# A four-layer graph network in float32: the bias rows of layers 0 and 2 added by DVE, and layer 0's own rows turned into the sums instead of multiplied by the identity

## What was changed

The bias row is copied to 64 columns of the PSUM tile SIDE at the start of layers 0 and 2, and DVE adds it to the scaled block with one more operation over 128x1792 values, in place. The bias product, the tables for it, the degree turns, ScalarE's copy of the degree columns and the semaphores of all these are gone; the weight products start their PSUM tiles themselves. ScalarE's squares of layer 0 wait for the addition (`u_made`). In layer 0 the own rows are brought into the sums with a transposition (`is_transpose=True`) against the full identity; layer 1 keeps its product.

```diff
--- before.py
+++ after.py
@@ -265,7 +265,7 @@
         gam = sb("gam", [P, D])
         bet = sb("bet", [P, D])
         eps1 = sb("eps1", [P, 1])
-        bias2 = sb("bias2", [D, D])
+        bias2 = GB[1][:, 512:640]
         lneps = sb("lneps", [P, 1])
         relid = sb("relid", [P, 1])
         halves = sb("halves", [P, 2])
@@ -304,7 +304,6 @@
         HIDDEN, ATTRIBUTE = TP[1], OP[2]
         MESSAGE = OP[1:3]
         MADE = {1: [OP[0], TP[0]], 3: OP[0:3]}
-        deg_turned_t, bias_rows = hm_off[0:D, :], HT[0:D, 0:W]
         BR0, BR2, BRL2 = (brows[:, P * i:P * (i + 1)] for i in range(3))
         BRE = brows[:, 3 * P:]
         MASKED = [C[i // 2][:, (i % 2) * GW:(i % 2 + 1) * GW] for i in range(4)]
@@ -404,10 +403,7 @@
         order_seen = sem("order_seen")
         rows_in = sem("rows_in")
         rows_turned = sem("rows_turned")
-        deg_ready = signal("deg_ready", {"node0": 4, "node2": 4})
-        deg_in = sem("deg_in")
-        deg_turned = sem("deg_turned")
-        deg_kept = sem("deg_kept")
+        u_made = signal("u_made", {"node0": 4})
         counts_in = sem("counts_in")
         starts_ready = sem("starts_ready")
         window_dst_in = sem("window_dst_in")
@@ -596,8 +592,8 @@
             for a in range(2):
                 weight(WR[a * D:(a + 1) * D, :].rearrange("d (r o) -> d r o", r=RP), RW[a * RP:(a + 1) * RP].rearrange("r d o -> d r o"))
             weight(bdM[0:R, :], REmb)
-            weight(bias2[0:32, :], b0.unsqueeze(0).broadcast_to([32, D]))
-            weight(bias2[32:64, :], bL2.unsqueeze(0).broadcast_to([32, D]))
+            for a, frm in ((0, b0), (D, bL2)):
+                weight(bias2[:, a:a + D], frm.unsqueeze(0).broadcast_to([P, D]))
             weight(gam[:, :], gamma.unsqueeze(0).broadcast_to([P, D]))
             weight(bet[:, :], beta.unsqueeze(0).broadcast_to([P, D]))
             weight(eps1[:, :], eps_gin.broadcast_to([P, 1]))
@@ -1165,7 +1161,10 @@
                     to = AGG[q % 2][:, c * P:(c + 1) * P]
                     if n < 2:
                         lo = (2 * g + pair) * P
-                        nc.tensor.matmul(to, H[s][:, lo:lo + P], (ident if n == 0 else ident_eps)[:, 0:P], start=True, stop=False)
+                        if n == 0:
+                            nc.tensor.matmul(to, H[s][:, lo:lo + P], ident[:, :], start=True, stop=False, is_transpose=True)
+                        else:
+                            nc.tensor.matmul(to, H[s][:, lo:lo + P], ident_eps[:, 0:P], start=True, stop=False)
                     for w in range(2):
                         t = 2 * pair + w
                         ins = nc.tensor.matmul(to[w * D:(w + 1) * D, :], WIN[s % 2][:, (g * GW4 + t) * D:(g * GW4 + t + 1) * D],
@@ -1174,17 +1173,14 @@
 
             def scaled_products(n, k, s, i, q):
 
-                node, at = f"node{n}", 32 if n else 0
+                node = f"node{n}"
                 pe.wait_ge(z_turned.sem, z_turned.value(node, k, 4 * s + q + 1))
                 if q == 0:
-                    pe.wait_ge(deg_ready.sem, deg_ready.value(node, k, s + 1))
                     if i is None or i > 0:
                         pe.wait_ge(op_taken.sem, op_taken.value(node, k, s))
                 lo, width = QUARTERS[q]
-                nc.tensor.matmul(RES[:, lo:lo + width], ET[at:at + NI, (s % 2) * P:(s % 2 + 1) * P],
-                                 bias_rows[at:at + NI, lo:lo + width], start=True, stop=False)
                 for c in range(lo, lo + width, P):
-                    ins = nc.tensor.matmul(RES[:, c:c + P], TT[:, c:c + P], (bdL2 if n else bd0)[:, :], start=False, stop=c + P == lo + width)
+                    ins = nc.tensor.matmul(RES[:, c:c + P], TT[:, c:c + P], (bdL2 if n else bd0)[:, :], start=True, stop=True)
                 ins.then_inc(op_made.sem, 1)
 
             def scaled_block(n):
@@ -1308,19 +1304,6 @@
                 adds = [(add_rows, 0, 0)] if n == 1 else []
 
                 def together():
-                    if n == 0:
-                        pe.wait_ge(deg_in, 1)
-                        for b in range(NBLK):
-                            if b == NBLK // 2:
-
-                                pe.wait_ge(deg_kept, 1)
-                            at = b % (NBLK // 2) * P
-                            ins = nc.tensor.transpose(RES[0:D, at:at + P], C[0][:, b * D:(b + 1) * D], ident[:, :])
-                            if b % (NBLK // 2) == NBLK // 2 - 1:
-                                ins.then_inc(deg_turned, 1)
-                        pe.wait_ge(deg_kept, 2)
-                    elif n == 2:
-                        pe.wait_ge(deg_in, 2)
                     if n == 1:
                         rotate(pe, [(attribute_turns, 0, 0), (mlp_block, AHEAD, 0), (message_tiles, 0, 0)])
                     else:
@@ -1502,11 +1485,6 @@
                 act.wait_ge(message_taken.sem, message_taken.value("edge1", k, 2 * s + 2))
                 act.sem_inc(messages_made.sem, 1)
 
-            def degrees(n):
-                def part(k, s, i):
-                    nc.scalar.activation(ET[0:D, (s % 2) * P:(s % 2 + 1) * P], deg_turned_t[:, bass.ds((k * 4 + s) * P, P)], ACT.Copy).then_inc(deg_ready.sem, 1)
-                return part, AHEAD, 0
-
             def z_turns(n, q):
                 node = f"node{n}"
                 lo, width = QUARTERS[q]
@@ -1547,7 +1525,7 @@
                 return part, AHEAD, 0
 
             def u_squares(k, s, i):
-                act.wait_ge(op_taken.sem, op_taken.value("node0", k, s + 1))
+                act.wait_ge(u_made.sem, u_made.value("node0", k, s + 1))
                 nc.scalar.activation(H[s][:, :], hidden_rows(s)[:, :], ACT.Square).then_inc(usquared.sem, 1)
 
             def norm_parts(n, nth=1):
@@ -1580,7 +1558,7 @@
                 first, second, third = (window_loads(n, g) for g in ACT_GROUPS)
                 if n == 0:
                     square, root = ((part, AHEAD + 2, 0) for part, _, _ in norm_parts(0))
-                    return [degrees(0), t[0], square, (u_squares, AHEAD + 1, 0), root, t[1], (lengths, AHEAD + 1, 0), first, t[2], second,
+                    return [t[0], square, (u_squares, AHEAD + 1, 0), root, t[1], (lengths, AHEAD + 1, 0), first, t[2], second,
                             t[3], third]
                 if n == 1:
                     h, r = [hiddens(q) for q in range(4)], [results(1, q) for q in range(4)]
@@ -1589,7 +1567,7 @@
                             r[2], h[3], root2, r[3], third, (message_tiles, 0, 0)]
                 if n == 2:
                     square, root = norm_parts(2)
-                    return [degrees(2), t[0], first, t[1], square, second, t[2], root, third, t[3]]
+                    return [t[0], first, t[1], square, second, t[2], root, third, t[3]]
                 h, r = [h_turns(q) for q in range(4)], [results(3, nth) for nth in range(8)]
                 return [h[0], h[1], t[0], first, h[2], h[3], t[1], r[0], second, t[2], r[1], r[2], t[3], r[3], third, *r[4:]]
 
@@ -1609,10 +1587,6 @@
 
             def act_layer(n):
                 def together():
-                    if n == 0:
-                        for half in range(2):
-                            act.wait_ge(deg_turned, half + 1)
-                            nc.scalar.activation(deg_turned_t[:, half * W:(half + 1) * W], RES[0:D, :], ACT.Copy).then_inc(deg_kept, 1)
                     rotate(act, together_parts(n))
 
                 def apart():
@@ -2132,7 +2106,11 @@
                     dve.wait_ge(op_made.sem, op_made.value(node, k, 4 * s + 4))
                     step(v.tensor_tensor(rows(hidden_rows(s)), rows(RES), spread(nodes(rdeg if n else dinv, b), NI), ALU.mult))
                     dve.sem_inc(op_taken.sem, 1)
-                return part, AHEAD + 1, 1
+                    u = hidden_rows(s)
+                    step(v.tensor_tensor(rows(u), rows(u), SIDE[:, 384:448].unsqueeze(1).broadcast_to([P, NI, D]), ALU.add))
+                    if n == 0:
+                        dve.sem_inc(u_made.sem, 1)
+                return part, AHEAD + 1, 2
 
             def bend(k, s, i):
                 rows_in_place(1, k, s, i)
@@ -2245,17 +2223,9 @@
 
                 def together():
 
-                    if n == 0:
-                        by_block = C[0].rearrange("p (b t) -> p b t", t=D)
-                        for at, table in ((0, dinv), (32, rdeg)):
-                            step(v.reciprocal(by_block[:, :, at:at + NI], table.rearrange("p (b i) -> p b i", i=NI)))
+                    step(v.tensor_copy(SIDE[:, 0:P], iota[:, :]))
                     if n in (0, 2):
-                        at = slice(16 * n, 16 * n + NI)
-                        step(v.tensor_tensor(bias_rows[at, :].rearrange("r (w f) -> r w f", f=D),
-                                             ident[at, at].unsqueeze(2).broadcast_to([NI, NI, D]),
-                                             bias2[at, :].unsqueeze(1).broadcast_to([NI, NI, D]), ALU.mult))
```

(3 more changed lines are left out.)

## The program it belongs to

```python
# N = 100000 nodes, D = 64, 50000 edges sorted by dst; layer 0: GCN, 1: GIN, 2: mean, 3: relations
h = maximum(layernorm(x), 0);  x = x + layer0(h, W0, b0)
h = maximum(layernorm(x), 0);  x = x + layer1(h, ...)
h = maximum(layernorm(x), 0);  x = x + layer2(h, WL2, bL2)
h = maximum(layernorm(x), 0);  x = x + layer3(h, ...)

# layer 0 (the loops make a node's own row part of its sum)
h = x @ W
deg = segment_sum(ones, d, N);  deg_inv_sqrt = deg ** (-0.5)
norm = deg_inv_sqrt[s] * deg_inv_sqrt[d]
u = segment_sum(h[s] * norm[:, None], d, N) + b
return proj(expmap0(u, C), C)          # a factor per row, from the row's length

# layer 2
msg_sum = segment_sum(feature[src], dst, N)
deg = segment_sum(ones, dst, N)
return (msg_sum / maximum(deg, 1.0)[:, None]) @ W.T + b
```

## Baseline

| | |
|---|---|
| median of 3 runs | 5535.25 us (5525.1 to 5545.1) |
| the profiled execution | 5526.44 us, span 5524.8 us |
| busy share of the span: TensorE, DVE, GpSimd, ScalarE | 67%, 69%, 42%, 21% |
| granted TensorE clock, mean | 0.829 |
| DMA queues: largest, next | 40.9%, 6.1% of 16 engines |

### One profiled run, no edit

The page is one execution under the profiler, slowest core; times in us unless marked ns, Lnnn a source line. Parts: engine busy times, 40 slices in busy tenths (PEclk is TensorE's granted clock), DMA queues, the critical chain, the costliest instruction groups (busy, mean ns, idle before and its releaser), DMA issues.

```text
span 5524.8 us, 72957 instructions
## 1 busy us (share of the span) xinstructions
PE 3701.1 (67%) x20059; PEld 2148.8 (39%) x20059; DVE 3821.6 (69%) x3882; ACT 1146.0 (21%) x1912; POOL 2327.2 (42%) x2400
## 2 busy tenths in 40 slices
PE   0000004998997676776775488876999999947777
PEld 0000002555554344444453255542333333336666
DVE  3433363767667277677677487776999999957777
ACT  0111000323223132232232121121111111113333
POOL 2777505544420733333310677606666666500000
PEclk9999996656556788888886566668999999979999
DMA  7321297777763454454442577742222222258886
GB/s 128 67 54 33 36 297 156 175 176 192 172 166 126 118 152 127 127 154 135 126 145 70 145 210 215 212 154 72 61 57 64 54 63 55 52 132 208 219 206 175
DMA packets 1358266, 730.00 MB, mean 132 GB/s; under 512 B 1267945, under 2 KB 1272288, under 8 KB 1357844
## 3 DMA queue, kind: packets, MB, share of 16 engines
q1 hardware_dynamic: 1088884, 612.41, 40.9%
q0 software_dynamic: 75664, 71.40, 6.1%
q10 hardware_dynamic: 193536, 44.13, 4.1%
HBM read 456.40 MB, written 279.74 MB: 133 GB/s over the span
## 4 chain that ended last, share of the span: by engine, by line
PE 34%; DVE 25%; issue 16%; POOL 9%; DMA 5%; SPq 4%; ACT 3%; ACTq 2%; DVEq 1%; POOLq 0%
DVE C L2315 9%; PE PS L1171 8%; POOL degree_d L861 7%; PE PS L1168 6%; PE PS L1187 5%; PE PS L1184 5%; DVE X L2143 3%; DMA messages_d<-GR 2%; POOL GR L869 2%; PE PS L1207 2%; PE PS L1370 2%; DVE PS L2152 2%; ACTq L1575 2%; DVE A L2168 2%; DVE A L2133 1%
## 5 line engine op out<-in xcount | busy, mean ns | idle before, releaser
L869 POOL DMA_INDIRECT GR<-h_odd,ix x1176 | 1138.9, 968 | 1264.3 <-issue 697.7
L869 POOL DMA_INDIRECT GR<-h_even,ix x784 | 767.2, 979 | 969.6 <-DVEq L2103 731.5
L2315 DVE SCALAR_TENSOR_TENSOR C<-X,relcol,PS 128x896 f32<-128x896 f32 x896 | 962.6, 1142 | 61.5 <-PE PS L1370 29.7
L1370 PE MATMUL PS<-C,WR 128*64 128x512 f32 x3584 | 862.0, 606 | 18.8 <-DVE C L2315 17.2
L2113 DVE TENSOR_TENSOR A<-PS,local 128x512 f32<-128x512 f32 x784 | 528.4, 690 | 378.4 <-PE PS L1171 245.6
L1519 ACT ACTIVATE TT<-PS 128x512 f32<-128x512 f32 x448 | 243.7, 544 | 1256.8 <-PE PS L1171 1046.1
L861 POOL DMA_INDIRECT degree_d<-GR,wx x392 | 400.4, 1021 | 198.8 <-issue 119.2
L1828 DVE TENSOR_REDUCE st<-H 128x14 f32<-128x896 f32 x280 | 290.7, 1080 | 279.6 <-ACT H L1407 272.6
L1171 PE MATMUL PS<-A 128*64 128x128 f32 x3136 | 370.8, 353 | 154.3 <-DMA A<-messages_d 84.5
L1370 PEld LDWEIGHTS PS<-C,WR 128*64 128x64 f32 x3584 | 213.1, 136 | 541.6 <-DVE C L2315 394.6
L1171 PE MATMUL PS<-A,WIN 128*64 128x128 f32 x3136 | 363.9, 346 | 82.3 <-DVE A L2113 68.8
(11 more groups left out here) (253 smaller groups left out, 5563.1 us busy)
## 6 DMA issues: line engine op xcount, KB each, us to landing
x_stream<-X SPq DMA_DIRECT2D x84, 896.0 KB, 3.9
X<-x_stream SPq DMA_DIRECT2D x84, 896.0 KB
X<-in_x SPq DMA_DIRECT2D x81, 896.0 KB
h_even<-H SPq DMA_DIRECT2D x56, 896.0 KB, 6.9
messages_d<-GR SPq DMA_DIRECT2D x112, 448.0 KB, 7.0
h_odd<-H SPq DMA_DIRECT2D x56, 896.0 KB, 5.7
H<-h_odd SPq DMA_DIRECT2D x56, 896.0 KB
A<-messages_d SPq DMA_DIRECT2D x896, 32.0 KB
```

Of the source, the lines that this page charges most:

```text
L869: pool.indirect_dma_start(G[s][:, j * D:(j + 1) * D], None, SOURCE[phase], bass.IndirectOffsetOnAxis(ap=ix[s][:, j:j + 1], axis=0)).then_i ...
L1370: ins = nc.tensor.matmul(to[half * D:(half + 1) * D, :], weights, mask[:, lo:lo + SPLIT], start=r == 0, stop=r == RP - 1 + side)
L2315: v.scalar_tensor_tensor(out=to, in0=kinds, scalar=relcol[:, r:r + 1], in1=(TPS, TPD)[side][:, 0:CW], op0=ALU.is_equal, op1=ALU.mult).then ...
```

## On the chip

The kernel now needs 1.7% less time.

| | before | after |
|---|---|---|
| median | 5530.18 us (4 runs) | 5437.89 us (4 runs, 5433.08 to 5441.69) |
| ratio of after to before | | 0.9834, 95% interval 0.9818 to 0.985 |
| span of the profiled execution | 5524.8 us | 5439.9 us |
| busy TensorE, DVE | 3701.1, 3821.6 us | 3274.1, 3918.4 us |

The account below looks back on a forecast made before the run. It took DVE to bound both layers after the change: -115 us in layer 0 and -8 in layer 2, together -123, cut to -115 for DMA. Predicted 5420 us, range 5375 to 5475 us.

Parts of the forecast that it names:

- DVE's gaps in layer 0: Layer 0, per block: 2.5 us of waits and gaps beside DVE's 21.8 + 2.0, giving 26.3 us, -115 us over 28.
- The start of layer 0: Start of layer 0: the degree turns there lie beside gathers, so removing them gains nothing.
- Layer 2: Layer 2 blocks: DVE 17.1 + 2.0 us, gap shrinking from 3.7 to about 2.5, 21.6 us a block, -8 us.
- TensorE's terms: TensorE per block: bias products 6.3 us less, layer 0's turns 5.4 less; falls to 15.9 in layer 0, 11.9 in layer 2.
- The other side: DVE-TensorE handshake keeps its gaps, 56 additions lie in the path whole: 5648 us; slower by over 0.3% given 0.04.
- DMA, named as a brake: DMA, busy 0.77 in layer 0 already, holds back some of the -123 us, leaving say -115 us.

Follow-up runs that it names:

- the turns alone: Kernel before, with only layer 0's own rows entering by transposition instead of identity product, bias products kept: 5491.08 us, ratio 0.9939.
- The bias part alone: Whole change, but layer 0's own rows enter by the product with the identity again: 5441.22 us, ratio 0.9852 to the kernel before.

## Afterwards

### Why the prediction was right, and where its terms were off

**The main cause.** In layer 0 of the kernel before, TensorE was busy 91% of the time and set the pace, 30.45 us a block; with the turns alone, which take work from TensorE and nothing from DVE, a block fell to 28.93 us. The whole change takes some 10 us a block from TensorE (27.6 to 17.8) and gives DVE 2.0 us more, and the pace passes to DVE: 27.83 us a block, DVE 83% busy. That is -70.7 us over 27 blocks and the largest piece of the 92 us (85 us between the two profiled executions). That DVE sets the pace afterwards was shown by leaving the additions out: the kernel then took 5321.7 us, and a block was shorter by the addition's whole 2.0 us in layer 0 (28.6 to 26.6) and in layer 2 (21.4 to 19.4). The prediction had this mechanism: DVE's stretch bounds both layers after the change, and the relief of TensorE is worth only what lies above it. It forecast -115 us, and -92 us came. The sum came nearer than its terms did, and that was luck: layer 0's blocks brought 71 us where 115 had been put down, and layer 3 lost 18 us that nobody had foreseen, while 25 us at the start of layer 0 and 8 us more than forecast in layer 2 made up for part of it.

**Which part brings it.** The prediction did not divide the gain. The bias part alone gave -79 us (ratio 0.985), the turns alone -29 us (0.994), both together -92 (0.983). With the bias products gone DVE already sets the pace, and the turns find little more to shorten there (28.03 and 27.83 us a block). Alone they leave TensorE as the bound. Twelve of the 27 blocks then ran at a granted clock of 0.50, the lower of its two levels (1.2 GHz), and took 30.3 to 31.1 us with TensorE busy 90 to 92% of the time; the kernel before had five such blocks, of 34.3 to 34.6 us. At that clock the turns thus save some 3.5 us a block, but over the layer the clock was 0.57 where it had been 0.61, and the mean block became only 1.5 us shorter. So part of what the turns take from TensorE went with its clock; no run tells what made the clock choose.

**DVE's gaps in layer 0: the term that was too small.** Forecast was DVE's 21.8 + 2.0 us of work, which is right (23.9 measured in the middle of the layer), plus 2.5 us of waits and gaps, which is not: they are 4.7 us there. 2.2 us of them are one wait: group 6 of a block and group 0 of the next write the same one-hot buffer back to back, and DVE stands until TensorE has used the first. The prediction took the handshake for what is left of the period beside TensorE's busy time (2.9 us), and carried it over to DVE, an engine with other waits. In layer 2 it did the same with TensorE's 3.7 us. With another buffer for group 6 the layer fell to 26.04 us a block (26.7 in its middle), close to the 26.3 forecast, and the kernel to 5379.6 us. Moving the addition behind the next one-hot matrix changed nothing (27.81 us a block), so it is the buffer and not the order of the long DVE operations.

**The start of layer 0: put at nothing, worth 25 us.** The prediction held that the degree turns lie beside gathers. But the tables for them, two reciprocals and the diagonal of bias rows, stood on DVE ahead of the index copies that release those gathers. In the timeline of the kernel before:

```profile
846.87 5.05 DVE L2251 RECIPROCAL C<-dinv 128x784 f32<-128x784 f32 x1 [0.79 <-DVE ST L2227]
851.96 5.05 DVE L2251 RECIPROCAL C<-rdeg 128x784 f32<-128x784 f32 x1
857.05 2.01 DVE L2254 TENSOR_TENSOR HT<-ident,bias 28x1792 f32<-28x1792 f32 x1
...
859.53 1.14 DVE L2102 COPY ix<-src_q 128x14 int32<-128x14 int32 x4
```

12.1 us on the path, gone after. The first block has no DVE work of another block beside it, and there TensorE was busy nearly all the time from its first product to the first scaling, 32.8 us before and 17.3 after. With the turns alone it was 28.5 us, with the bias part alone 19.8. The granted clock in these stretches was 0.50 before and with the turns alone, 0.68 with the bias part alone and 1.00 after. The whole change with another one-hot buffer took 17.1 us there at 0.66, no more than the 17.3 at 1.00, but how much of the 15.5 us is work and how much clock was not separated.

**Layer 2.** Forecast -8 us, measured -16.5: DVE waited less than had been left for it (21.25 us a block, not 21.6); its wait for the weight products, 84.9 us over both layers before, was 5.3 us after.

**Layer 3: not foreseen, +18 us.** Its code is unchanged, and it took 570.7 us from its first store to its last, 552.6 before. ScalarE's program had become shorter, and in layer 3 ScalarE now halts 3.9 and 2.3 us, waiting for nobody, each of the four times its loop goes round. With 57 idle instructions put into a branch that is never taken, to bring the loop back to where it stood, the halts vanished and layer 3 took 555.9 us, the kernel 5417.1. All five kernels with the shorter program have the halts, and layer 3 took 563.0 to 570.7 us in them, so the halts cost less in some of them than in this pair. The cause is the loop's place in ScalarE's program, and the traces show instructions being fetched there: the queue q14, which brings instructions, moved 134 packets in the changed kernel, 112 before and 114 with the idle instructions, and two of its packets start inside each pair of halts and none in the loop without them. The Trainium skill, Runtime: NRT & Kernel Launch, Instruction fetch mechanics, fits this: instructions come in blocks of 256 of which two are held, and a taken branch to a block that is not held has to fetch it first. The trace agrees in the fetch at the loop's turn; its packets are of 8 KB, and which blocks were held it does not show.

**TensorE's terms.** A turn was to save 0.38 us over an identity product (0.68 to 0.3). The message products behind start 0.72 us after an identity product and 0.41 us after a turn; first the kernel before, then the one with the turns alone, at a granted clock of 0.50 in both:

```profile
912.38 0.80 PE L1168 MATMUL PS<-ident,H 128*128 128x128 f32 x2
...
913.10 0.70 PE L1171 MATMUL PS<-A 128*64 128x128 f32 x4
```

```profile
1505.67 0.48 PE L1169 MATMUL PS<-ident,H 128*128 128x128 f32 x1
1506.08 0.70 PE L1174 MATMUL PS<-A,WIN 128*64 128x128 f32 x4
```

So 0.31 us each at this clock, 4.3 us a block where 5.4 had been put down. Over the whole of layer 0, with the clocks that came, TensorE's busy time was 27.9 us a block before, 25.8 with the turns alone, 20.4 with the bias part alone and 18.1 with both, where 15.9 had been forecast. That cost nothing that the runs show, as TensorE was no longer the bound. The Trainium skill, TensorE: Matmul & The Clock Gate, Terms, calls the transpose mode 4 times faster for float32; here a turn with its weight load was 1.8 times faster than the product with its own, and the measurement decides.

**The other side.** The danger named was that DVE and TensorE keep their gaps and the additions lie in the path whole, 5648 us. The second half is true, the additions do count whole; the first is not, as DVE's wait for the weight products fell from 84.9 us to 5.3. DMA, named as a brake, held nothing back: with the one-hot buffer changed it went from a share of 0.78 to 0.85 and the blocks still got shorter.

### What to carry to other kernels

When work moves from the engine that sets the pace to the next one, compute the new floor from both and ask which part of the relief still counts: here one of the two reliefs was nearly the whole gain, and the second, on top of it, shortened layer 0's 27 blocks by 5 us of 757 and its first block by 2.6 us. Do not carry over "period minus busy time" as a lump; look in the timeline for which buffer each wait is for, since a ring of three used 0, 1, 2, 0, 1, 2, 0 puts two uses of one buffer side by side at each block's edge. And a change that shortens an engine's program can slow a later, untouched loop: compare the stages that were not changed as well.

### What the runs showed of the hardware that had not been expected

- A loop on ScalarE halted 3.9 and 2.3 us at each round or not at all, by its place in the program, with packets of the instruction queue inside the halts: 570.7 and 555.9 us for the same 28 blocks of layer 3.
- With the turns alone, so with less work on TensorE, 12 of 27 blocks of layer 0 ran at a granted clock of 0.50, and five in the kernel before; TensorE was busy 89% of the layer where it had been 92%. Such a block took 30.3 to 31.1 us, one between 1200 and 1400 us mostly 27.1 to 27.5.
